# Three moves in a two-pass mixture-of-experts kernel: the last stores of even passes, the count of the last route, the slots of the third

**Profiler page.** One profiled execution on the slowest core, in us unless ns is written; L12 is line 12 of the kernel. 1 busy time (PEld: TensorE's weight loads), 2 busy tenths in 40 slices (PEclk: granted clock), 3 DMA queues, 4 the chain that ended last, 5 costly groups with the idle time before them and its releaser, 6 DMA issues.

```text
span 690.9 us, 14587 instructions
## 1 busy us (share of the span) xinstructions
PE 511.0 (74%) x3813; PEld 457.5 (66%) x3818; DVE 366.0 (53%) x1752; ACT 338.2 (49%) x686; POOL 454.9 (66%) x487
## 2 busy tenths in 40 slices
PE   3504000899959999587884699844999999998887
PEld 3304000899959989455672467643999898998786
DVE  5797700233312555546578935672566535565672
ACT  6123000577736766564652556522666556776500
POOL 2067777777746777777765477771777764777772
PEclk9997555899979999799995699975899999999989
DMA  8999911888857987311111011113687648999794
GB/s 319 360 312 369 383 49 54 261 285 287 269 167 244 292 261 252 115 53 55 53 48 34 28 54 51 55 49 103 213 283 233 218 150 244 280 284 276 207 340 170
DMA packets 80639, 134.07 MB, mean 194 GB/s; under 512 B 12432, under 2 KB 37584, under 8 KB 78544
## 3 DMA queue, kind: packets, MB, share of 16 engines
q1 hardware_dynamic: 64896, 96.75, 42.7%
q0 software_dynamic: 15616, 36.73, 16.8%
q10 hardware_dynamic: 80, 0.03, 0.0%
HBM read 64.26 MB, written 69.21 MB: 193 GB/s over the span
## 4 chain that ended last, share of the span: by engine, by line
PE 34%; POOL 29%; issue 15%; DVE 9%; DMA 8%; ACT 4%; SPq 1%; DVEq 0%; ACTq 0%; POOLq 0%
POOL sorted_in L446 18%; POOL yg L462 11%; PE bank L599 6%; PE bank L610 6%; DMA sorted_out<-yout 5%; PE bank L683 4%; PE bank L586 3%; PE bank L758 3%; PE bank L735 3%; DVE res L1310 2%; PE bank L748 2%; ACT xln L828 1%; PE bank L524 1%; DVE stats L1040 1%; PE bank L512 1%
## 5 line engine op out<-in xcount | busy, mean ns | idle before, releaser
L446 POOL DMA_INDIRECT sorted_in<-xln,pos x256 | 251.0, 980 | 135.8 <-issue 77.1
L462 POOL DMA_INDIRECT yg<-sorted_out,pos x192 | 184.8, 962 | 81.8 <-issue 71.3
L1335 DVE COPY wk<-keys_sb 128x128 f32 x512 | 90.4, 259 | 165.4 <-PE bank L599 148.2
L599 PE MATMUL bank<-sxT,wk 128*128 128x128 f32 x1024 | 140.3, 281 | 4.3 <-ACT sxT L899 4.3
L610 PE MATMUL bank<-vals_sb,hT 128*128 x1024 | 136.2, 277 | 0.3 <-issue 0.3
L586 PE MATMUL bank<-ident,xin 128*128 128x128 f32 x512 | 81.2, 285 | 74.6 <-DMA xin<-sorted_in 51.8
L599 PEld LDWEIGHTS bank<-sxT,wk 128*128 128x128 f32 x1024 | 128.3, 197 | 6.9 <-ACT sxT L899 5.9
L610 PEld LDWEIGHTS bank<-vals_sb,hT 128*128 128x128 f32 x1024 | 125.4, 193 | 0.8 <-issue 0.5
L899 ACT COPY sxT<-bank 128x512 f32<-128x512 f32 x128 | 75.6, 590 | 102.9 <-PE bank L586 102.8
L586 PEld LDWEIGHTS bank<-ident,xin 128*128 128x128 f32 x512 | 63.0, 147 | 77.8 <-issue 76.8
L913 ACT COPY yout<-bank 128x512 f32<-128x512 f32 x128 | 74.9, 585 | 50.7 <-PE bank L610 31.7
(11 more groups left out here) (161 smaller groups left out, 571.2 us busy)
## 6 DMA issues: line engine op xcount, KB each, us to landing
xin<-sorted_in SPq DMA_DIRECT2D x128, 256.0 KB
sorted_out<-yout SPq DMA_DIRECT2D x128, 256.0 KB
sorted_in<-work SPq DMA_DIRECT2D x16, 1024.0 KB, 12.4
sorted_in<-xln,pos POOLq DMA_INDIRECT x256, 2.2
yg<-sorted_out,pos POOLq DMA_INDIRECT x192
res<-in_L_attn_x_dram SPq DMA_DIRECT2D x8, 256.0 KB, 5.7
out_dram<-res SPq DMA_DIRECT2D x8, 256.0 KB, 3.6
vals_sb<-sorted_out,restart POOLq DMA_INDIRECT x16, 6.0
```

The lines of the kernel that those rows point to most:

```text
L446: nc.gpsimd.indirect_dma_start(out=Xs[h], out_offset=bass.IndirectOffsetOnAxis(ap=pos[:, t, k:k + 1], axis=0), in_=xln[:, t, :], in_offset ...
L462: nc.gpsimd.indirect_dma_start(out=yg[:, m % YR, k, :], out_offset=None, in_=Ys[h], in_offset=bass.IndirectOffsetOnAxis(ap=pos[:, h * HT + ...
L599: last = nc.tensor.matmul(bank23[:, s, q * P:(q + 1) * P], wk[:, u, q, :], sxT[:, s, q * P:(q + 1) * P], start=True, stop=True)
L1335: last = nc.vector.tensor_copy(wk[:, s, q, :], keys_sb[:, bass.ds(e, 1), :].rearrange("p o d -> p (o d)"))
```

**Old kernel.**

| what | us |
|---|---|
| median of 3 runs (lowest to highest) | 692.97 (691.63 to 695.07) |
| the profiled execution | 692.71, span 690.9 |
| busy: PE / GpSimd / DVE / ACT | 511.0 / 454.9 / 366.0 / 338.2 |
| gathers of pass 0 | from 209.83 |
| scatter for pass 2 | from 387.01; its last transfer is issued at 468.36 |
| first loads of pass 2 | from 470.61 |
| scatter for pass 3 | from 484.16; its last transfer is issued at 565.63 |
| gathers of pass 2 | from 577.68 |

**Task.**

```python
def _L0_ffn_ref(x, expert_sel, keys, values):
    xf = x.reshape(-1, d)
    sel = jax.nn.sigmoid(xf @ expert_sel.T)
    sel_val, sel_idx = jax.lax.top_k(sel, 4)
    gates = zeros((N, 64)).at[jnp.arange(N)[:, None], sel_idx].set(sel_val)
    h = jnp.einsum('nd,kde->nke', xf, keys)
    scores = jax.nn.relu(h) * gates[:, :, None]
    return jnp.einsum('nke,kev->nv', scores, values)

x = L0_attn_x
x = x + 0.5 * ffn(layernorm(x))
x = x + attention(layernorm(x))      # Q, K, V of 128, causal softmax
x = x + 0.5 * ffn(layernorm(x))
```

**Modification.** The last two stores of passes 0 and 2 are issued by ACT, right behind the copy that fills their buffer. In the route of pass 3, TensorE counts and ranks first and then begins pass 2; ACT begins pass 2 behind the three activations of `dense` instead of ahead of them. In the route of pass 2, DVE takes the slots of the first four tiles right behind their ranks and ahead of the next combine; they stood later, in the attention's preparation.

```diff
@@ sync: the tail of a pass @@
-                    store(g, n0 + g, g % 2)
+                    if h == 1 or g < NG - LAG:
+                        store(g, n0 + g, g % 2)
@@ tensor: route @@
                     route_logits(r, RC - 1)
-                    if r == HALVES + 1:
-                        experts(HALVES, rest=False)
...
                 last.then_inc(rank_mm, 1)
+                if r == HALVES + 1:
+                    experts(HALVES, rest=False)
@@ scalar: experts, step @@
                         nc.scalar.copy(yout[:, u % 2, :, :].rearrange("p q d -> p (q d)"), bank45[:, u % 2, :]).then_inc(y_ready, 1)
+                        if r % HALVES == 0 and g is not None and g >= NG - LAG:
+                            act.wait_ge(y_ready, n + 1)
+                            act.dma_start(Ys_g[0][g], yout[:, u % 2, :, :]).then_inc(y_stored[u % 2], 16)
@@ vector: route @@
                 if r == HALVES:
                     shifts(ATT_BASE[1] + 1, 1)
+                    me.wait()
+                    slots_of(h, slice(0, CH))
                 ranks_of(slice(CH, HT)).then_inc(ranks_out, 1)
@@ vector: attend(1) @@
                     attend_spread(pair, 2)
-                    slots_of(0, slice(0, CH))
                     combine_next(3 * CH + 2)
```

**Effect.** New time over old: 0.9756, so faster.

The changed kernel takes 675.63 us (median; 675.25 to 679.38) against 692.97 us, a ratio of 0.9756 (95% interval 0.9731 to 0.9781), so 17.3 us less. The profiled execution took 679.38 us, the longest of its five; its span is 677.6 us against 690.9.

The account below looks back on a forecast made before the run. The prediction took the kernel, where the change acts, to be bound by chains that cross engines, not by a busy engine. Its terms, 5 + 10 = 15 us, took 692.97 us to 678 us, range 672 to 685.

Parts of the forecast that it names:

- the second term: Last route: counting first and the earlier slots bring TensorE's turn at 482.46 to about 472.5, 10 us sooner.
- The stores and the gathers behind them: End of first pass: stores on ACT's queue leave at about 197 us, so the gathers start about 8 us earlier.
- TensorE itself can't give the whole 8 us back.: Second pass: TensorE limits what the 8 us earlier gathers bring; 5 us were counted.
- the 5 us at the end: The gain counted for the stores on ACT's queue at the end of the first pass: 5 us.
- The count, the loads and the slots: Last route: count at about 465; the third scatter, holding the third pass's loads, moves about 4.5 us, beside the stores' 5.
- The last scatter, and ACT's queue in pass 2: Fourth scatter starts some 12 us earlier and is no new limit; ACT's queue brings nothing for the third pass's stores.
- From the third pass on everything shifts together.: From the third pass (pass 2) on, everything was to move earlier together, with the sum being 15 us.
- The way to the other side: Earlier gathers and scatters collide with slot loads, slowing second and third passes by 16 us or more: 694 us; slower 0.02.

**Why the prediction held, and where its steps missed.**

The main cause of the 17.3 us is that TensorE no longer holds the last route's count behind its wait for the loads of pass 2 (the first pass of the second mixture), and that these loads leave 13.3 us earlier. Together they let TensorE get on with pass 2 16 us sooner (its third turn there at 466.32 us instead of 482.46). Before, TensorE waited 13.58 us for that pass's loads, worked on them, and only then counted for the last route (477.14), although the scan that the count reads had ended at 464.8. Now it counts directly behind the scan (458.54), and the loads arrive meanwhile. Of the three parts, the moved count is worth the most by the measured ratios to the kernel before, taken times 693 us: putting it back alone costs 7.1 us (685.04 us, ratio 0.9859 against 0.9756), putting the stores back 4.7 us (682.35 us), putting the slots back 2.7 us (680.88 us, an amount that the intervals of the times don't separate from none). The medians as they stand differ by more, 9.4, 6.7 and 5.3 us. The order of the count's and the slots' cost is not beyond the intervals either; that neither the count nor the stores carry it alone is: each by itself gives 7.3 and 5.5 us.

**The predicted time.** 678 us (672 to 685), forecast as 5 us from the stores and 10 us from the count and the slots together. Measured were 675.63 us, with 4.7 us from the stores on top of the others and 12.2 us from count and slots without the stores (ratio 0.9824). By these the second term was 2 us too small, but the interval of that run (9.4 to 15.0 us) holds the 10 as well.

**The stores and the gathers behind them.** Expected was a start about 8 us earlier, at about 201 us; it was 200.29 instead of 209.83. The stores left at 196.34 and 197.42 us, right behind their copies, where SyncE had issued them from 202.78 on. The Trainium skill, "DMA: Bandwidth & Descriptors", section "Anatomy of one DMA — SWDGE (gpsimd) path", says that a semaphore wait happens on the sequencer that issues a transfer, ahead of its dispatch; the trace agrees, for a store whose data were ready at about 196.8 us was held until 203.25, by SyncE's wait for the scatter of the next pass (to 200.97) and the four loads issued behind it.

**"TensorE itself can't give the whole 8 us back."** This step held in part. In the profile of the changed kernel the combine that ends pass 1 came 9.2 us earlier, and the scan of the next route 8.3 us, although TensorE's last products of the pass came only 4.9 us earlier (274.56 us instead of 279.43). There the chain that ended last runs over GpSimd's gathers and the combine that waits for them, as it did before, and not over TensorE; DVE waited 22.3 us for gathers from 204 to 300 us before, and 9.2 us after the change. But three other profiles with early stores (the stores moved alone, the slots put back, all stores on SyncE's queue with those of pass 0 ahead of its wait) have TensorE in the chain at the end of pass 1, as the step said. From the first gather of pass 0 to the scan in the route of pass 2 it takes 161.7 to 162.1 us in the three profiles with late stores and 163.0 to 164.7 us in the five with early ones: 0.9 to 3.0 us are given back, where the prediction counted 3. So the 5 us at the end are nearly right in part by luck, for some was lost in places that the prediction had not told apart.

In the changed kernel's profile the attention's preparation gave 2 us back (the scan of the last route came only 6.3 us earlier), in one step of TensorE at a lower clock, told below; from scan to scan it took 92.9 us there, 90.8 before, and 89.8 to 91.0 in the six other profiles. And with the stores alone, 7 us of shift at the begin of pass 2 became 3.1 us by its end in that profile; why that pass took longer was not tried.

**The count, the loads and the slots.** That TensorE's count waited behind loads, and that the loads have to move as well for the whole gain, was right. With the count moved alone, TensorE counts 12.5 us sooner, but stands idle 5.41 us for loads that still leave at 471.66 us, and the kernel gains 7.3 us. The earlier slots cut GpSimd's wait ahead of the third scatter from 12.33 to 7.66 us, 4.7 us as predicted (about 4.5). Together with the stores that moves the loads by 13.3 us, where the prediction's 4.5 and 5 add up to 9.5: the stores' share was the part that was too small.

**The last scatter, and ACT's queue in pass 2.** That the last scatter becomes no new limit, and that ACT's queue brings nothing in pass 2, both held. The last scatter started 17.7 us earlier (expected were some 12); it issued its final transfer at 548.20 us, and the first loads of the last pass left 4.7 us later, at 552.94, so it is no limit. With all stores back on SyncE's queue, and only those of pass 0 put ahead of its wait, the kernel takes 676.49 us (ratio 0.9717, 0.9686 to 0.9748). The changed kernel, with ACT's queue, takes 675.63 us (0.9731 to 0.9781), the same within the intervals. The Trainium skill, "DMA: Bandwidth & Descriptors", section "Issuing engines are not separate DMA queues", says that transfers of all issuing engines run on the same 16 DMA engines, and that a further issuer saves sequencer time only; these two times agree. What SyncE's queue cost here was its order, 6.4 us for a store behind a wait.

**"From the third pass on everything shifts together."** In the profiled execution it didn't quite: 16.1 us at TensorE's third turn were 15.1 at the gathers and 13.3 at the end. That execution took 679.38 us, 3.75 more than the median, so part of the loss belongs to it.

**The way to the other side.** Feared was that earlier gathers and scatters collide with loads and slow the passes by 16 us or more. From TensorE's third turn of pass 2 to the end, the profiled executions took 208.4 us before and 211.3 after, 2.9 us more, and part of that belongs to the execution; a collision of the feared size did not come.

**What to carry to other kernels.**

Where an in-order engine has two jobs ready to be ordered, put the one whose input is already there ahead of the one that waits for a transfer: the whole wait of the second then covers the first. A store behind another transfer's wait in the same queue delays whoever needs it; moving it ahead of that wait in the same queue did as much here (676.49 us) as another engine's queue (675.63). And when two paths meet, moving one gives only the slack up to the other (12.5 us moved, 7.3 gained); both have to move for the whole.

**What the runs showed of the hardware.**

I had not expected that a step of the attention's preparation would change its length with the change. TensorE's third projection took 5.9 us at the lower granted clock in the changed kernel, and 3.1 us at the full one before. The windows (from:to, length, busy us and instructions of PE, PEld, DVE, ACT and POOL, granted clock as a share of 2.4 GHz, DMA share, GB/s), changed kernel first:

```profile
385.50:388.60 3.10, 0.00 (x0) 0.00 (x0) 3.00 (x18) 3.08 (x7) 2.46 (x3) 0.83 0.18 63
388.60:394.50 5.90, 5.86 (x16) 3.78 (x17) 0.40 (x1) 1.96 (x3) 4.38 (x6) 0.51 0.13 44
394.50:397.00 2.50, 2.50 (x13) 1.54 (x12) 0.69 (x1) 1.25 (x2) 1.89 (x3) 1.00 0.15 52
```

```profile
390.40:396.60 6.20, 6.14 (x16) 3.88 (x16) 5.36 (x31) 3.15 (x9) 4.68 (x6) 0.52 0.12 42
396.60:397.30 0.70, 0.00 (x0) 0.00 (x1) 0.70 (x2) 0.65 (x2) 0.70 (x1) 1.00 0.28 94
397.30:400.40 3.10, 3.10 (x16) 2.14 (x17) 0.03 (x1) 1.95 (x3) 2.19 (x4) 1.00 0.12 42
```

In the changed kernel TensorE stood idle for 3.1 us ahead of that step, and the step ran at 0.51, the 1.2 GHz level. Before, it was the second projection that ran at 0.52, the idle time behind it was 0.70 us, and the third ran at 1.00. So both kernels have a slow step here, but before it took up time in which TensorE would have waited for its next tiles. In the changed kernel no wait stood behind it: its third projection began 8.7 us earlier than before (388.64 against 397.30 us) and its fourth only 5.9 (394.52 against 400.41). That loss is the 2.8 us by which the step was longer, and it covers the 2 us (8.3 to 6.3) by which the shift shrank between the scans of the two last routes. The idle time ahead of the step doesn't settle its clock: with the count put back TensorE stood idle for 3.20 us ahead of the third projection as well, and the second and third both ran in full-clock time (1.02 us for the pair of matmuls that took 1.91). Which step is slow differs between runs of nearly the same code.
